# First attention: value products of the last own batch moved behind the last output product

## The edit

The last two of the 89 pieces, OV0 and OV1 of the last own batch (n = 3), leave the spread over the steps t = 24 to 31: 23 pieces now share the 32 places. TensorE runs the two behind the last `out_product` (t = 32), ahead of its last transposes of `xn` (t = 33). VectorE copies OV0 behind the last variance and OV1 behind the last `absmax`. The copies go to `va[2]` from slot 1 on, and wait for the weighted values of group 6 (all value slots are free then). The store of this batch has a semaphore of its own, `v1_last`, allocated outside the stage: SyncE issues it as its last work of the stage and doesn't wait for it, and ScalarE awaits it in the FFN stage at t = 1.

```diff
--- before.py
+++ after.py
@@ -144,7 +144,7 @@
     done.then_inc(chain, 1)
 
 
-def stage_attn0(nc, ap, dram, keep, w4, ffw, w_gate, xnT, x_first, c_first, c_parts):
+def stage_attn0(nc, ap, dram, keep, w4, ffw, w_gate, xnT, x_first, c_first, c_parts, v1_last):
 
 
     ROWS = STACK + 2 * HALF
@@ -153,6 +153,7 @@
     K0, K1, V0, V1, X0, X1, Q0, Q1 = range(8)
     PIECES = 8
     AHEAD = 16
+    LATE = 2
     FIRST_ORDER = (K0, K1, X0, X1, Q0, Q1, V0, V1)
     kind = lambda j: (j // PIECES, FIRST_ORDER[j] if j < PIECES else j % PIECES)
     place_of = lambda g, i: PIECES * g + (i if g else FIRST_ORDER.index(i))
@@ -288,10 +289,21 @@
                 if quarter % 2:
                     do(AHEAD + place)
             elif t < B:
-                rest, places = NPIECES - W_FIRST, 4 * B - 2 * single
+                rest, places = NPIECES - LATE - W_FIRST, 4 * B - 2 * single
                 first = 4 * t + quarter - 2 * single
                 for j in range(W_FIRST + first * rest // places, W_FIRST + (first + 1) * rest // places):
                     do(j)
+            elif t == B and quarter % 2:
+                do(NPIECES - LATE + quarter // 2)
+
+        def in_batches(t, quarter, do):
+
+            if t < B:
+                between(t, quarter, do)
+
+        def own_v(n, rows, a):
+
+            return va[n % 2][rows, a, :, :] if n < OWN - 1 else va[2][rows, a.start + 1:a.stop + 1, :, :]
 
         def own_view(tile):
 
@@ -342,11 +354,12 @@
                                 .then_inc(c_loaded[n % 2], 16)
 
                 def store_own_v(n):
+                    done = v1_stored[n % 2] if n < OWN - 1 else v1_last
                     sp.wait_ge(v_ready, 2 * NG + 2 * n + 2)
                     sp.dma_start(dram["v1"][n, 0:2 * KC, :].rearrange("(a p) n -> p a n", p=KC),
-                                 va[n % 2][:, 0:2, :, :].rearrange("p a h d -> p a (h d)")).then_inc(v1_stored[n % 2], 16)
-                    sp.dma_start(dram["v1"][n, 2 * KC:S, :], va[n % 2][0:TAIL, 2, :, :].rearrange("p h d -> p (h d)"))\
-                        .then_inc(v1_stored[n % 2], 16)
+                                 own_v(n, slice(0, KC), slice(0, 2)).rearrange("p a h d -> p a (h d)")).then_inc(done, 16)
+                    sp.dma_start(dram["v1"][n, 2 * KC:S, :].rearrange("(a p) n -> p a n", a=1),
+                                 own_v(n, slice(0, TAIL), slice(2, 3)).rearrange("p a h d -> p a (h d)")).then_inc(done, 16)
 
                 def store_own_k(n):
                     sp.wait_ge(lo_ready, 2 * (NG - 1) + n + 1)
@@ -464,13 +477,13 @@
                     between(t, 3, piece)
                 for u in range(SLOTS):
                     sp.wait_ge(stored[u], 16 * sum((2 if t < OWN else 1) for t in range(u, B - G, SLOTS)))
-                store_own_v(OWN - 1)
+                sp.wait_ge(line_stored, 16)
+                sp.wait_ge(column_here, 16)
                 store_own_k(OWN - 1)
                 for u in range(2):
                     sp.wait_ge(k1_stored[u], 16 * PARTS * OWN // 2)
-                    sp.wait_ge(v1_stored[u], 16 * 2 * OWN // 2)
-                sp.wait_ge(line_stored, 16)
-                sp.wait_ge(column_here, 16)
+                    sp.wait_ge(v1_stored[u], 16 * 2 * ((OWN - u) // 2))
+                store_own_v(OWN - 1)
 
             @block.tensor
             def _(pe):
@@ -641,14 +654,14 @@
                         shifted(t, 1)
                     if ahead:
                         scores(t + 1, 0)
-                    between(t, 0, piece)
-                    between(t, 1, piece)
+                    in_batches(t, 0, piece)
+                    in_batches(t, 1, piece)
                     if tail:
                         turn_o(t - 1)
                     if main:
                         shifted(t, 2)
                         shifted(t, 3)
-                    between(t, 2, piece)
+                    in_batches(t, 2, piece)
                     if tail:
 
                         pe.wait_ge(on_ready, t)
@@ -659,9 +672,12 @@
                     if ahead:
                         turn_minus(t + 1, 0)
                         scores(t + 1, 1)
-                    between(t, 3, piece)
+                    in_batches(t, 3, piece)
                     if tail:
                         out_product(t - 1)
+                    if t == B:
+                        piece(NPIECES - 2)
+                        piece(NPIECES - 1)
                     if t == 0:
                         pe.wait_ge(line_here, 2 * 16)
                         nc.tensor.matmul(M_[0:H, 0:LINE], rel, onehot, start=True, stop=True).then_inc(line_mm, 1)
@@ -863,11 +879,12 @@
                                               ALU.subtract).then_inc(rest_ready, 1)
                         else:
 
-                            dve.wait_ge(pv_mm, 2 * G * (NG - 2))
+                            dve.wait_ge(pv_mm, 2 * G * (NG - 2 if n < OWN - 1 else NG - 1))
                             dve.wait_ge(piece_mm, j + 1)
-                            wait_from_one(dve, v1_stored[n % 2], 16 * 2 * (n // 2))
+                            if n < OWN - 1:
+                                wait_from_one(dve, v1_stored[n % 2], 16 * 2 * (n // 2))
                             rows, a = (KC, slice(0, 2)) if i == OV0 else (TAIL, slice(2, 3))
-                            dve.tensor_copy(va[n % 2][0:rows, a, :, 0:DK], bank(j)[0:rows, 0:(a.stop - a.start) * D]
+                            dve.tensor_copy(own_v(n, slice(0, rows), a)[:, :, :, 0:DK], bank(j)[0:rows, 0:(a.stop - a.start) * D]
                                             .rearrange("p (a h d) -> p a h d", h=H, d=DK)).then_inc(v_ready, 1)
                     g, i = kind(j)
                     if g >= NG:
@@ -972,13 +989,15 @@
                         dve.bn_aggr(mv[:, :], st[:, :]).then_inc(aggr, 1)
                         dve.wait_ge(aggr, t - 1)
                         dve.tensor_scalar(ve[:, :], mv[:, 1:2], EPS, None, ALU.add).then_inc(var_eps, 1)
+                    if t == B + 1:
+                        piece(NPIECES - 2)
                     if ahead:
                         greatest(t + 1, 0)
 
                     several = 2 * t >= W_FIRST - AHEAD
-                    between(t, 0, whole)
+                    in_batches(t, 0, whole)
                     if several:
-                        between(t, 1, whole)
+                        in_batches(t, 1, whole)
                     if tail:
                         dve.wait_ge(oT_mm, t)
                         dve.reciprocal(rsum[:, :], oT[:, :, DK]).then_inc(rsum_ready, 1)
@@ -987,14 +1006,16 @@
                                           rsum[:, :].rearrange("p (h n) -> p h n", n=1).to_broadcast([T, H, DK]),
                                           ALU.mult).then_inc(on_ready, 1)
                     if not several:
-                        between(t, 1, piece)
+                        in_batches(t, 1, piece)
                     if not several:
-                        between(t, 1, next_rows)
+                        in_batches(t, 1, next_rows)
                     if behind:
                         dve.wait_ge(xn_ready, t - 1)
                         dve.tensor_reduce(keep["absmax"][0:T, t - 2:t - 1], xn[:, :], AX_X, ALU.max,
                                           apply_absolute_value=True).then_inc(absmax, 1)
-                    between(t, 2, whole)
+                    if t == B + 1:
+                        piece(NPIECES - 1)
+                    in_batches(t, 2, whole)
                     if tail:
                         dve.wait_ge(onT_ready, t)
                         wait_from_one(dve, xnT_ready, t - 1)
@@ -1002,7 +1023,7 @@
                                           ALU.subtract).then_inc(onT_low, 1)
                     if ahead:
                         greatest(t + 1, 1)
-                    between(t, 3, whole)
+                    in_batches(t, 3, whole)
                     if t in W_SCALES:
                         dve.wait_ge(w_loaded[W_SCALES.index(t)], 16)
                         weight_scales(dve, w4, W_SCALES.index(t), w_scaled)
@@ -1086,7 +1107,7 @@
                                 quantise_weights(pool, w4, k, w_scaled, w_chain)
 
 
-def stage_ffn(nc, ap, dram, keep, ffw, w_gate, xnT, up, split, gate, o_own, sc, late, early, early_loaded):
+def stage_ffn(nc, ap, dram, keep, ffw, w_gate, xnT, up, split, gate, o_own, sc, late, early, early_loaded, v1_last):
 
 
 
@@ -1209,6 +1230,8 @@
                 high(0)
                 high(1)
                 for t in range(NG):
+                    if t == 1:
+                        act.wait_ge(v1_last, 2 * 16)
                     for m in range(0, FC - 2, 2):
                         out(0, t, m)
                     if t + 2 < NG:
@@ -1912,6 +1935,7 @@
         ("q1", (OWN, PARTS, D, T), BF16),
         ("x1", (OWN, T, D), F32), ("xn1T", (C, 128, B, T), F32),
     )}
+    v1_last = nc.alloc_semaphore(name="v1_last")
```

(4 more changed lines are left out.)

## What the kernel has to compute

```python
# x (32, 100, 256), ctx_1024 (32, 361, 256); 16 heads of 16
x = x + tanh(g_xattn[0]) * L0_xattn(layernorm(x), ctx_1024, ctx_1024)   # causal: keys 0 to 99 only
x = x + tanh(g_ffn[0])   * L0_ffn(layernorm(x))      # 16-bit fake quantisation by the maximum over ALL batches
x = x + tanh(g_xattn[1]) * L1_xattn(layernorm(x), ctx_1024)             # all 361 keys
x = x + tanh(g_ffn[1])   * L1_ffn(layernorm(x))

def L1_xattn(query_states, kv):                      # what the moved work belongs to
    k = shape(kv @ wk)                               # "own" keys, 361 rows a batch
    v = shape(kv @ wv)                               # "own" values, 361 rows a batch
    ...
```

## Baseline

| what | value |
|---|---|
| time, median of 3 runs | 659.41 us (659.28 to 660.74) |
| profiled execution: its own time / span of its slowest core | 661.55 us / 659.5 us (core 4) |
| spans of all cores | 650.5 to 659.5 us |
| PE busy / DVE / ACT / POOL, share of the span | 75% / 71% / 65% / 26% |
| granted TensorE clock, mean of the span, core 4 | 0.877 |
| own pieces of the first attention in the trace | about 283 to 336 us |
| first instructions of the FFN stage | 349.9 us |

### Profiler output for the unedited kernel

How to read it: one execution, slowest core, us unless ns; L and a number is a source line. 1 busy time by engine, 2 the same in 40 slices (tenths; PEclk the granted TensorE clock), 3 DMA queues, 4 the chain that set the end, 5 groups by cost and what they waited for, 6 DMA issues and landing times. The chain is left out here.

```text
span 659.5 us, 13427 instructions; the slowest of 8 cores (650.5 to 659.5 us)
## 1 busy us (share of the span) xinstructions
PE 496.3 (75%) x4835; PEld 423.4 (64%) x4835; DVE 468.4 (71%) x1088; ACT 431.7 (65%) x758; POOL 170.6 (26%) x225
## 2 busy tenths in 40 slices
PE   3759998889999999889865999967710008588884
PEld 3646887778888888767644999956610008357662
DVE  4644798888787877665554784697888976577972
ACT  4325778677878788855622654799996963567561
POOL 2212236477667676121210000000000001600000
PEclk9876999899999999999985999999965558558997
DMA  5896777877666757503525000010051017473000
GB/s 153 186 202 164 175 167 155 192 169 160 146 157 151 153 126 150 127 17 92 139 58 190 1 1 0 1 41 1 0 113 55 0 31 154 99 141 73 8 8 12
DMA packets 47979, 65.42 MB, mean 99 GB/s; under 512 B 15366, under 2 KB 44395, under 8 KB 45963
## 3 DMA queue, kind: packets, MB, share of 16 engines
q1 hardware_dynamic: 46427, 63.28, 42.5%
q10 hardware_dynamic: 1488, 1.29, 0.6%
HBM read 46.57 MB, written 17.95 MB: 98 GB/s over the span
## 5 line engine op out<-in xcount | busy, mean ns | idle before, releaser
L913 DVE TENSOR_REDUCE b_S<-b_S 100x8 f32<-100x800 f32 x64 | 63.7, 995 | 25.6 <-PE b_S L542 25.6
L732 ACT CAST b_qs<-b_ST 16x400 bf16<-16x400 f32 x128 | 56.0, 483 | 35.0 <-PE b_ST L569 34.1
L73 PE MATMUL c_P<-up,late 128*128 128x400 f32 x288 | 56.5, 349 | 14.2 <-ACT up L1193 14.2
L741 ACT ACTIVATE b_p<-b_ST 100x400 f32<-100x400 f32 x128 | 57.5, 500 | 11.5 <-PE b_ST L542 10.6
L73 PEld LDWEIGHTS c_P<-up,late 128*128 128x128 f32 x288 | 51.3, 188 | 19.2 <-ACT up L1193 15.0
L1888 POOL TENSOR_TENSOR h_rstd<-h_ve,neg_half 100x1 f32<-100x1 f32 x4 | 2.6, 641 | 208.4 <-DVE h_ve L109 208.4
L73 PE MATMUL c_P<-up,w_gate_high 128*128 128x400 f32 x192 | 52.5, 355 | 4.4 <-DVE up L1273 4.4
L1067 POOL TENSOR_TENSOR b_rstd<-b_ve,neg_half 100x1 f32<-100x1 f32 x32 | 17.8, 557 | 119.2 <-DVE b_ve L974 119.2
L539 PE MATMUL b_S<-b_pad_rhs,ones_ident 101*100 101x400 bf16 x128 | 44.1, 345 | 4.6 <-issue 4.6
L542 PEld LDWEIGHTS b_S<-b_ks,b_qs 96*100 96x100 bf16 x512 | 43.5, 130 | 6.3
L542 PEld LDWEIGHTS b_ST<-b_qs,b_ks 112*100 112x100 bf16 x512 | 43.3, 129 | 6.3
(11 more groups left out here) (327 smaller groups left out, 1601.3 us busy)
## 6 DMA issues: line engine op xcount, KB each, us to landing
b_qs<-scratch_q SPq DMA_DIRECT2D x16, 400.0 KB, 7.6
scratch_k<-b_kp SPq DMA_DIRECT2D x8, 600.0 KB, 5.5
b_ks<-scratch_k SPq DMA_DIRECT2D x8, 600.0 KB, 6.9
scratch_q<-b_qp SPq DMA_DIRECT2D x7, 600.0 KB, 3.7
b_ks<-scratch_k SPq DMA_DIRECT2D x8, 400.0 KB, 8.4
b_qs<-scratch_q SPq DMA_DIRECT2D x16, 200.0 KB, 5.0
scratch_xn1T<-xnT SPq DMA_DIRECT2D x28, 100.0 KB
up<-scratch_xn1T SPq DMA_DIRECT2D x7, 400.0 KB, 7.1
```

The source lines that it names most:

```text
L73: last = nc.tensor.matmul(out, left[a](c), right[b](c), start=(n == 0), stop=(n == len(terms) - 1))
L732: nc.scalar.copy(qs[t // G % 2][STACK:ROWS, HALF * h + 4 * b:HALF * h + 4 * b + 4, t % G * T:(t % G + 1) * T], ST[(4 * t + 2 * h) % len(ST ...
L741: nc.scalar.activation(p[r][:, :, :].rearrange("p j n -> p (j n)"), ST[n % len(ST)][0:T, 0:4 * T], ACT.Exp).then_inc(p_ready, 1)
L913: dve.tensor_reduce(top.rearrange("p (a j) -> p a j", a=2), SC[:, :, 0:4 * T].rearrange("p a (j n) -> p a j n", n=T), AX_X, ALU.max)\
```

## Expected

It took TensorE, busy nearly throughout t = 27 to 31, and the tail's chain of waiting engines as the places that count: 3.3 us lost, 2.6 us gained, so +0.7 us, 660.1 us, range 657.2 to 662.4 us.

## Measured

Slower: a run takes 1.1% more time than it did.

| | before | changed |
|---|---|---|
| median of 4 runs each | 659.62 us (659.28 to 660.74) | 667.27 us (665.78 to 668.84) |
| ratio, with its 95% interval | 1 | 1.0106 (1.0071 to 1.0141) |
| profiled execution: span of its slowest core | 659.5 us (core 4) | 663.8 us (core 2) |
| median of the cores' spans, each die | 652.6 and 654.0 us | 661.3 and 660.7 us |

The account below looks back on a forecast made before the run.

Parts of the forecast that it names:

- 2.6 us gained in the steps: Steps t = 27 to 31: taking OV0 and OV1 off busy TensorE gains 2.2 to 3 us, summed as 2.6.
- 3.3 us lost in the tail: Behind the last output product: the two products overfill TensorE's 3.07 us idle time, delaying the FFN stage 2.9 to 3.7 us.
- the way to a faster kernel: Products lift the clock to 2.4 GHz early: tail costs about 1 us, steps give the full 3.6 us, making 656.9 us.
- the terms given for it: Tail, before the last transposes: OV0 some 3.6 us, copy 0.69 us, OV1 1.1 to 2 us; stated total 5.6 to 6.5.
- 0.3 were forecast: Tail, behind the last transposes: the last copy and SyncE's issue of two stores before the barrier add some 0.3 us.
- The deferred store: FFN stage: the last batch's store lands under the first products and costs nothing.

## Afterwards

### Why the prediction was wrong

**The main cause.** The change made the kernel slower (667.27 us against 659.62, a ratio of 1.0106) because the store of the first own batch's keys is issued a step too late, and lands too late for the reuse of its buffer. The work in the tail isn't the cause: with the two products there and all other pieces in their old places the kernel took 659.92 us, beside 658.85 us for the kernel before timed with it. The forecast was 660.1 us, by 2.6 us gained in the steps against 3.3 us lost in the tail. Taking the last two pieces out of the spread shifts all the others: 23 on 32 places instead of 25. On SyncE, which issues in program order, the two pieces that carry the key store of batch n = 0 thereby went behind one more wait for `xnT`. The store was issued 2.7 us before the product whose copy needs its buffer, instead of 9.4 us. A load and two more groups of stores followed it closely, and it took 7.7 to 11.1 us to land instead of 3.8 to 4.3. ScalarE then waited 6.0 to 9.2 us for it, on every core, and TensorE behind it (8.27 us on the slowest). With SyncE alone put back to its old order the kernel took 657.41 us, beside 658.85 us for the kernel before timed with it: a ratio of 0.9985 (0.9962 to 1.0009), where the changed kernel has 1.0106 (1.0071 to 1.0141).

**The step that failed.** The prediction summed the steps as "2.2 to 3 us gained by the time of the last output product", from the durations of the two products taken out. It treated the new spread as work taken off TensorE and never looked at what the shift does to the other engines that follow the same list of places. A store on SyncE with a buffer's reuse behind it wasn't in the sum, nor in the way to a faster kernel that it named. In its place the runs showed a wait that lengthens the steps by 9.3 us in the mean of the eight cores (81.6 us with the wait, 72.3 us with only SyncE's order undone). The trace of before had the fact: the store at 302.09 us, SyncE's next wait ending at 311.51 us, and nothing in between.

**The gain in the steps, sized wrong.** Freed of that wait (SyncE in the old order) the steps took 72.3 us against 77.6 before, 5.3 us less where 2.2 to 3 were forecast. The two products moved alone, with all other pieces in their old places, gave 1.4 us. So some 4 us came from the new places: with them the two longest steps, 11.5 and 11.4 us, took 10.1 and 9.1 us. That the pieces there meet a free bank more often is my reading of it; no run isolated it.

**The tail, right in its mechanism and nearly in its size.** The forecast was that the two products wouldn't fit into the idle time before the last transposes, and that the FFN stage would begin 2.9 to 3.7 us later, counted from the last output product. Measured were 2.8 us (8.72 us against 5.91). Its terms miss in both directions. The last transposes began 5.1 us behind the output product, where 5.6 to 6.5 were forecast (the terms given for it, 3.6 + 0.69 + 1.1 to 2 us, make only 5.4 to 6.3). From the transposes to the FFN stage it took 3.2 us against 2.4, so 0.8 us more where 0.3 were forecast. The first product took 3.51 us, near the 3.6 forecast, at a granted clock of 0.53 in the mean; the same product in t = 31 of the kernel before took 1.99 us at 1.00. By the Trainium skill, "TensorE: Matmul & The Clock Gate", section "The HAM clock gate", TensorE runs at 1.2 GHz when idle and at 2.4 GHz when busy. This trace agrees, with these two durations at the two levels. The way to a faster kernel that the prediction named, that the products lift the clock early, came true in part: the clock was at 1.00 behind the first product, and the second took 1.12 us. That way would have made 656.8 us by its own terms, not the 656.9 us given.

**The deferred store, right.** The last store was to land under the FFN's first products at no cost. From the first issue of the FFN stage to the end the eight cores took 308.1 to 308.8 us, against 308.5 to 309.6 us in the kernel before.

**The sum of what was measured.** In the mean of the eight cores, from ScalarE's copy of `o_sb` in t = 24 to the first issue of the FFN stage: +9.3 us by the wait, -5.4 us in the steps freed of it, +3.7 us in the tail as a whole (16.25 us against 12.58). That makes +7.6 us, beside 7.65 us between the medians. On the slowest cores the tail is 3.4 us longer (16.1 us against 12.7): the 2.8 us above, and 0.6 us by which VectorE's 1.75 us on `w_gate_low` holds up the residual, since the step before it got shorter.

**How large is each part of the wait?** With a wait on SyncE that lets the key store land before anything is issued behind it the kernel took 662.59 us, a ratio of 1.0057 (1.0026 to 1.0088), and ScalarE waited 3.4 to 4.7 us. So of the 1.2% between the changed kernel and the one with SyncE's old order, 0.5% went with the transfers behind the store, and 0.7% stayed with the late issue. The split is a rough one, since this wait also delays the load and the stores behind it. The Trainium skill, "DMA: Bandwidth & Descriptors", section "Issuing engines are not separate DMA queues", says that DMAs started by ScalarE, SyncE or GpSimd run on the same 16 DMA engines and interleave, whichever engine started them. All transfers here are issued by SyncE; their landing times agree with the interleaving, with a maximum of 11.2 us for a key store among the others and 6.4 us with those held back.

**What stays open.** Among those transfers bytes moved more slowly than through the same number of DMA engines before: 58 to 229 GB/s at a DMA share of 0.9 or more, against 297 to 362 GB/s. Whether the eight cores hinder each other there, or the mix of loads and stores does it, wasn't tried.

### What to carry to other kernels

A change that takes two items out of an evenly spread list moves all the others, on every engine that walks the list. So go over each engine's own order, the one that issues DMAs above all: which wait now stands ahead of a store, and when is the store's buffer needed next. The two numbers to compare are the distance from issue to reuse and the landing time under the traffic of that moment; here the distance from the issue to the product whose copy needs the buffer fell from 9.4 us to 2.7 us, and the median landing time rose from 4.2 to 8.8 us by the same shift.

### What the runs showed of the hardware

The landing time of an unchanged key store (three transfers of 180.5 KB) went from a median of 4.2 us to 8.8 us when a load of 361 KB and two more groups of stores (384 KB and 542 KB) followed from 2 us behind it on. In that stretch the DMA engines were busy to nine tenths or more and moved 58 to 229 GB/s. These rows cut 306 to 323 us of the changed kernel, core 2, into 40 slices (busy tenths of the DMA engines, and what they moved):

```profile
DMA  0000186689999999999999999999999977868766
GB/s 0 0 0 0 43 229 123 108 146 150 140 187 133 119 95 58 94 105 118 142 147 173 180 129 223 202 170 133 180 229 159 124 151 165 141 144 146 120 114 111
```

and these 298 to 312 us of the kernel before, core 4, where the four slices of nine tenths moved 297 to 362 GB/s:

```profile
DMA  0000000000487567899998632000000000000000
GB/s 0 0 0 0 0 0 0 0 0 0 115 215 151 99 146 232 246 297 312 309 362 250 163 95 56 19 4 0 0 0 0 0 0 0 0 0 0 0 0 0
```

So the same busy share of the DMA engines stood for quite different rates, and a high share alone doesn't say how fast bytes move.
